# Head sums of attention: from a matmul that stacks them to transfers and GpSimd additions, with the last value batch kept whole

## The diff under test

The block of a head in `v_unit` has 16 columns of values and 16 columns of ones, so that `pv` holds the sum of probabilities in 16 rows, one beside each feature. TensorE's stack product and ScalarE's copy of its result are gone. Instead SyncE issues eight transfers a unit, each from 16 rows of `pv_sb` (2 KB a row) to all 128 partitions of `o_in` (512 bytes each), which lays the queries over the partitions as well; GpSimd adds the four partial sums in two additions, VectorE inverts 128 sums on each partition, GpSimd multiplies, and SyncE stores the rows of features to DRAM. After the last unit SyncE loads these rows, already transposed, and TensorE multiplies them by Wout with no transposes and no copies. The last value batch of a unit runs whole in the slot behind chunk 2 of the next step (tile 5) instead of in halves behind chunks 2 and 3, and ScalarE copies `pv` after tile 5 instead of after tile 7. The input `c_stack` and its load are gone.

```diff
-VCOL = 32
-O_COLS = QT * VCOL
+VCOL = 2 * D
+GROUPS = P // VCOL
+QG = P // D
+QW = QB // QG
...
+def exp_item(step, j):
+
+    return j if isinstance(step, int) and step == UNITS - 1 else j + (1 if j >= AUX_ITEM else 0)
...
+        o_rows = nc.dram_tensor("o_rows", (H, D, S), F32).ap()
...
-        o_sum = sb("o_sum", [P, QT, D + 1])
-        inv_sum = sb("inv_sum", [P, QT])
+        o_in = sb("o_in", [P, 2, GROUPS, QW])
+        o_pairs = sb("o_pairs", [P, 2, 2, QW])
+        o_sum = sb("o_sum", [P, 2, QW])
+        inv_sum = sb("inv_sum", [P, QW])
+        o_out = sb("o_out", [P, QW])
...
-        oT = sb("oT", [P, 2, KH, P])
+        oT = wide[:, :, :].rearrange("p t e -> p (t e)").rearrange("p (k s) -> p k s", k=KH)
...
+            def load_sums(s):
+
+                wait_alone(sp, pairs_summed, s - 1, sp_turns)
+                wait_alone(sp, pv_copied, s, sp_turns)
+                for g in range(GROUPS):
+                    for part in range(2):
+                        row = g * VCOL + part * D
+                        sp.dma_start(o_in[:, part, g, :], pv_sb[row:row + D, :]).then_inc(sums_loaded, 16)
+
+            def store_rows(s):
+
+                wait_alone(sp, o_scaled, s, sp_turns)
+                u = s - 1
+                head = u >> 3 if isinstance(u, int) else (u >> 3) & 15
+                sp.dma_start(o_rows[bass.ds(head, 1), :, bass.ds((u & 7) * QB, QB)].rearrange("h d q -> (h d) q"),
+                             o_out[:, :]).then_inc(o_stored, 16)
+
+            def step(i, t, exp=True, ahead=True, first=False, sums=True):
...
                         load_unit(s + 1, 1 - t, LOW, b_loaded[1 - t])
+                    if sums:
+                        load_sums(s)
                     wait_alone(sp, st_taken, aux_item(s) + 1, sp_turns)
                     for n in range(SHIFTS):
                         sp.dma_start(queries[SHIFT_AT + n:SHIFT_AT + n + 1, 1 - t, :].rearrange("a (q c) -> a q c", q=QT),
                                      max_rows[n * QT:(n + 1) * QT, 1 - t, :]).then_inc(b_loaded[1 - t], 16)
-
-
-            step(-1, 1, first=True)
-            step(0, 0, first=True)
+                    if sums:
+                        store_rows(s)
...
+            load_sums(UNITS - 1)
+            store_rows(UNITS - 1)
+
+            def load_rows(b):
+                wait(sp, o_stored, DMA * (UNITS - NQB + b + 1))
+                for k in range(KH):
+                    sp.dma_start(oT[:, k, b * QB:(b + 1) * QB],
+                                 o_rows[k * QG:(k + 1) * QG, :, b * QB:(b + 1) * QB].rearrange("h d q -> (h d) q")).then_inc(oT_loaded[b], 16)
+
+            for b in range(NQB - 1):
+                load_rows(b)
+            load_sums(UNITS)
+            store_rows(UNITS)
+            load_rows(NQB - 1)
...
-            def aux(s, maxima, sums):
+            def turn_maxima(s):
                 slot = 0 if isinstance(s, int) and s == -1 else (1 + AUX_ITEM) % STBUFS
                 score_slot(aux_item(s))
-                if sums:
-                    pe_wait(pv_copied, s)
-                    for qt in range(QT):
-                        last = nc.tensor.matmul(st[:, slot, qt * VCOL:(qt + 1) * VCOL], pv_sb[:, qt * P:(qt + 1) * P],
-                                                stack[:, :], start=True, stop=True)
-                if maxima:
-                    pe_wait(parts_ready, s + 2)
-                    last = nc.tensor.transpose(st[:, slot, O_COLS:O_COLS + P // 2].bitcast(F16)[0:SHIFTS * QT, 0:P],
-                                               max_parts[:, :], identh[:, :])
-                last.then_inc(st_full, 1)
+                pe_wait(parts_ready, s + 2)
+                nc.tensor.transpose(st[:, slot, 0:P // 2].bitcast(F16)[0:SHIFTS * QT, 0:P],
+                                    max_parts[:, :], identh[:, :]).then_inc(st_full, 1)
...
-                        if b < 0 and prev:
+                        if b < 0 and prev and j < LAST_AT:
                             pv_batch(s - 1, 1 - t, NBATCH + b, half)
-
-            step(-1, 0, exp=False, prev=False, aux_max=False, aux_sum=False)
+                        if j == LAST_AT and prev:
+                            pv_batch(s - 1, 1 - t, NBATCH - 1, 0)
+                            pv_batch(s - 1, 1 - t, NBATCH - 1, 1)
...
-            pe_wait(st_taken, item_base(UNITS))
-            pe_wait(pv_copied, UNITS)
-            for qt in range(QT):
-                last = nc.tensor.matmul(st[:, 1, qt * VCOL:(qt + 1) * VCOL], pv_sb[:, qt * P:(qt + 1) * P],
-                                        stack[:, :], start=True, stop=True)
-            last.then_inc(st_full, 1)
-
-            def project(n):
-                wait(pe, ot_copied, n + 1)
-                wait(pe, proj_added, n - 1)
+
+            for n in range(TILES):
+                pe.wait_ge(oT_loaded[n // QT], KH * DMA)
+                wait(pe, proj_added, n - 3)
                 for k in range(KH):
-                    last = nc.tensor.matmul(bank(2 + n % 2)[:, 0:E], oT[:, n % 2, k, :], wout_sb[:, k, :],
+                    last = nc.tensor.matmul(bank(n % 4)[:, 0:E], oT[:, k, n * P:(n + 1) * P], wout_sb[:, k, :],
                                             start=(k == 0), stop=(k == KH - 1))
                 last.then_inc(proj_ready, 1)
-
-
-            for n in range(TILES):
-                wait(pe, ot_copied, n - 1)
-                if n == 0:
-                    pe.wait_ge(out_scaled, UNITS)
-                for k in range(KH):
-                    last = nc.tensor.transpose(bank(n % 2)[:, k * P:(k + 1) * P], attn_out[:, n, k * P:(k + 1) * P], ident[:, :])
-                last.then_inc(ot_ready, 1)
-                if n:
-                    project(n - 1)
-            project(TILES - 1)
...
             def copy_pv(s):
                 wait(act, pv_done, NBATCH * s)
-                if not (isinstance(s, int) and s < 2):
-
-                    wait(act, st_full, item_base(s - 1) + AUX_ITEM + 1)
+                wait(act, sums_loaded, O_LOADS * (s - 1))
                 nc.scalar.activation(pv_sb[:, :], pv[:, :], ACT.Copy).then_inc(pv_copied, 1)
-            def aux(s, t, n, slot, maxima, sums):
-
-                wait(act, st_full, n + 1)
-                if sums:
-                    wait(act, out_scaled, s - 1)
-                    o_block = st[:, slot, 0:O_COLS].rearrange("p (q v) -> p q v", q=QT)[:, :, 0:D + 1]
-                    last = nc.scalar.activation(o_sum[:, :, :], o_block, ACT.Copy)
-                if maxima:
-                    if not (isinstance(s, int) and s < 1):
-                        wait(act, b_loaded[1 - t], B_LOADS * ((s + 1) >> 1))
-                    last = nc.scalar.activation(max_rows[:, 1 - t, :], st[:, slot, O_COLS:O_COLS + P // 2].bitcast(F16)[0:SHIFTS * QT, 0:P],
-                                                ACT.Copy)
-                last.then_inc(st_taken, 1)
-
-            def step(i, t, prev=True, aux_max=True, aux_sum=True):
+            def copy_maxima(s, t):
+
+                wait(act, st_full, aux_item(s) + 1)
+                if not (isinstance(s, int) and s < 1):
+                    wait(act, b_loaded[1 - t], B_LOADS * ((s + 1) >> 1))
+                slot = 0 if isinstance(s, int) and s == -1 else (1 + AUX_ITEM) % STBUFS
+                nc.scalar.activation(max_rows[:, 1 - t, :], st[:, slot, 0:P // 2].bitcast(F16)[0:SHIFTS * QT, 0:P],
+                                     ACT.Copy).then_inc(st_taken, 1)
+
+            def step(i, t, prev=True, turn=True):
                 s = 2 * i + t
                 for j in range(KT):
-                    if j == AUX_ITEM:
-                        aux(s, t, aux_item(s), (1 + AUX_ITEM) % STBUFS, aux_max, aux_sum)
-                    item = j + (1 if j >= AUX_ITEM else 0)
+                    if j == AUX_ITEM and turn:
+                        copy_maxima(s, t)
+                    item = exp_item(s, j)
                     wait(act, st_full, item_base(s) + item + 1)
                     wait(act, pv_done, NBATCH * s + j // BATCH + 1 - PBUFS // BATCH)
                     nc.scalar.activation(probs[:, j % PBUFS, :], st[:, (1 + item) % STBUFS, :], ACT.Exp, scale=0.25).then_inc(st_taken, 1)
-                    if j == BATCH + PV_AT + 2 and prev:
+                    if j == LAST_AT and prev:
                         copy_pv(s)
...
             copy_pv(128)
-            aux(128, 0, item_base(UNITS), 1, False, True)
-
-            for n in range(TILES):
-                act.wait_ge(ot_ready, n + 1)
-                wait(act, proj_ready, n - 1)
-                nc.scalar.activation(oT[:, n % 2, :, :].rearrange("p k s -> p (k s)"), bank(n % 2)[:, 0:KH * P], ACT.Copy).then_inc(ot_copied, 1)
...
             def invert(s):
-                wait(dve, st_taken, aux_item(s) + 1)
-                nc.vector.reciprocal(inv_sum[:, :], o_sum[:, :, D]).then_inc(inv_ready, 1)
+                wait(dve, o_summed, s)
```

(105 more changed lines are left out.)

## The computation

```python
xn = layernorm(x)                                   # (1, 4096, 256)
q, k, v = split(xn @ Wqkv)                          # 16 heads, 16 features each
attn = softmax(q @ k.T / sqrt(16))                  # per head, 4096 x 4096
a = (attn @ v).reshape(1, 4096, 256) @ Wout
e = argmax(xn @ wr)                                 # one expert a token
y = gelu(xn @ w1[e]) @ w2[e]
out = x + a + y
```

## Where the time went without the edit

| | before |
|---|---|
| time, median of 3 (lowest to highest) | 3110.71 us (3109.51 to 3111.7) |
| the profiled execution: its time, its span | 3109.28 us, 3107.4 us |
| PE busy over the span | 2964.5 us (95%) |
| DVE busy | 2504.2 us (81%) |
| ACT busy | 2436.4 us (78%) |
| POOL busy | 428.1 us (14%) |
| in 1500 to 1522 us: PE, DVE, ACT, POOL busy | 21.59, 20.83, 20.15, 2.36 us |
| in 2700 to 3107 us: PE, DVE, ACT, POOL busy | 381.24, 61.70, 101.58, 97.07 us |
| granted TensorE clock, share of full speed, mean | 0.988 |

### Its profile

How to read it: one execution, slowest core, us unless ns; L and a number is a source line. 1 busy time by engine, 2 the same in 40 slices (tenths; PEclk the granted TensorE clock), 3 DMA queues, 4 the chain that set the end, 5 groups by cost and what they waited for, 6 DMA issues and landing times. The chain is left out here.

```text
span 3107.4 us, 99055 instructions
## 1 busy us (share of the span) xinstructions
PE 2964.5 (95%) x27826; PEld 1262.1 (41%) x27826; DVE 2504.2 (81%) x2663; ACT 2436.4 (78%) x4786; POOL 428.1 (14%) x1275
## 2 busy tenths in 40 slices
PE   6989999999999999999999999999999999989998
PEld 3423333333333333333333333333333333378887
DVE  5699999999999999999999999999999999321111
ACT  5268898898988998888898898988888898822221
POOL 0001111111111111111111100011111111013231
PEclk9889999999999999999999999999999999999999
DMA  6212222222222222222221111111112122135553
GB/s 195 74 30 46 46 46 46 46 46 46 45 45 41 43 43 46 46 46 46 46 46 46 45 45 41 43 43 46 46 46 46 46 46 46 70 114 212 210 205 128
DMA packets 90445, 204.62 MB, mean 66 GB/s; under 512 B 30881, under 2 KB 68007, under 8 KB 72231
## 3 DMA queue, kind: packets, MB, share of 16 engines
q1 hardware_dynamic: 83498, 187.89, 24.7%
q0 software_dynamic: 6912, 16.28, 1.5%
HBM read 182.59 MB, written 22.85 MB: 66 GB/s over the span
## 5 line engine op out<-in xcount | busy, mean ns | idle before, releaser
L828 DVE TENSOR_REDUCE chunk_max<-ring 128x1 f32<-128x1024 f32 x2048 | 2364.8, 1214 | 172.4 <-PE ring L480 166.1
L700 ACT ACTIVATE big<-st 128x512 f32<-128x512 f32 x4096 | 2190.6, 596 | 159.3 <-PE st L471 101.3
L512 PE MATMUL pv<-big,v_unit 128*32 128x256 f32 x16384 | 1310.1, 391 | 66.4 <-POOL v_unit L961 46.2
L480 PE MATMUL ring<-keys,queries 48*128 48x512 f16 x4096 | 1256.6, 385 | 13.7 <-DVE chunk_max L828 11.3
L471 PE MATMUL st<-queries,keys 51*128 51x512 f16 x4096 | 1256.7, 382 | 10.6 <-issue 8.5
L471 PEld LDWEIGHTS st<-queries,keys 51*128 51x128 f16 x4096 | 340.7, 93 | 890.3 <-issue 794.6
L512 PEld LDWEIGHTS pv<-big,v_unit 128*32 128x32 f32 x16384 | 326.5, 108 | 705.8 <-issue 692.1
L480 PEld LDWEIGHTS ring<-keys,queries 48*128 48x128 f16 x4096 | 352.2, 93 | 54.8 <-DVE chunk_max L828 42.9
L990 POOL TENSOR_TENSOR wide<-o_sum,inv_sum 128x64 f32 (+1 forms) x128 | 37.5, 293 | 1710.6 <-DVE inv_sum L835 1698.5
L727 ACT ACTIVATE big<-ring,b_sb 128x256 f32<-128x256 f32 x184 | 77.0, 470 | 241.4 <-PE ring L603 241.4
L603 PE MATMUL ring<-big,v_all 128*128 128x256 f32 x736 | 164.7, 382 | 0.8 <-DVE big L919 0.8
(11 more groups left out here) (107 smaller groups left out, 906.2 us busy)
## 6 DMA issues: line engine op xcount, KB each, us to landing
keys<-k_parts SPq DMA_DIRECT2D x256, 256.0 KB
v_all<-w SPq DMA_DIRECT2D x46, 1024.0 KB, 7.1
keys<-k_parts SPq DMA_DIRECT2D x256, 128.0 KB
queries<-q_parts SPq DMA_DIRECT2D x256, 32.0 KB
queries<-max_rows SPq DMA_DIRECT2D x384, 1.0 KB
x_sb<-x SPq DMA_DIRECT2D x4, 1024.0 KB, 9.7
token_rows<-wide SPq DMA_DIRECT2D x4, 1024.0 KB, 4.6
q_parts<-wide SPq DMA_DIRECT2D x32, 128.0 KB
```

Of the source, the lines that this page charges most:

```text
L480: ins = nc.tensor.matmul(ring[:, c % 2, half, :], queries[0:SPLIT_ROWS, t, qt * P:(qt + 1) * P], keys[0:SPLIT_ROWS, t, kc * KCHUNK + half ...
L512: last = nc.tensor.matmul(pv[c:c + VCOL, lo:hi], v_unit[:, t, j, :], probs[:, j % PBUFS, lo:hi], start=(j < 4 and half == 0), stop=(j >= K ...
L700: nc.scalar.activation(probs[:, j % PBUFS, :], st[:, (1 + item) % STBUFS, :], ACT.Exp, scale=0.25).then_inc(st_taken, 1)
L828: nc.vector.tensor_reduce(chunk_max[:, t, c // NKC, c % NKC:c % NKC + 1], ring[:, c % 2, :, :].rearrange("p a b -> p (a b)"), axis=X_AXIS, ...
```

## Measured

The edit saved 2.2% of the run time.

| | before | after |
|---|---|---|
| time, median of 4 | 3110.11 us | 3042.77 us (3040.45 to 3044.82) |
| ratio after / before | | 0.9783, 95% interval 0.9766 to 0.9800 |
| the profiled execution: time, span | 3109.28, 3107.4 us | 3040.45, 3038.6 us |
| end of the last value matmul to the end of the span | 394.75 us | 397.3 us |

The kernel is 67.3 us faster. The last row is worked out from the traces: the last value matmuls end at 2710.28 + 2.37 us before and at 2638.93 + 2.37 us after. So all of the gain lies ahead of that point, 71.4 us by these two traces, and 2.6 us of it are lost behind it.

A forecast was written before the change was run, and what follows sets the result against it. VectorE nearly full, held up by TensorE: 20.05 us less 1.43 of gaps plus 0.15 plus 0.25 gives 19.0, 0.83 under the mean, 105 us over 126 units. Predicted 3005 us, 8 in 10 between 2962 and 3060.

The forecast's parts named there:

- The main cause of the gain: Mid-unit, eight stack-product matmuls (1.08 us) leave TensorE; VectorE's 0.99 us idle time there was to close.
- What sets the unit: Through attention VectorE is nearly full and TensorE holds it up; neighbouring units take 19.60 and 20.05 us.
- The batch kept whole: Last value batch, undivided, delays chunk 3 by 0.64 us; about 0.7 us of second ring buffer room hides most.
- VectorE's first gap: First half of the longer unit: VectorE's 0.44 us idle shrinks, as the last value batch ends one slot earlier.
- The reciprocal: New on VectorE in each unit, over 128 columns; estimated 0.15 us more than the 0.17 us over 4.
- The transfers: Eight a unit, 5.2 us of SyncE issue, landing some 13 us in; the total wanted at 16 to 17 us.
- The strongest way to a slower kernel: Sums queue behind key loads, VectorE waits some 2 us every unit, about 3250 us; slower had chance 0.07.
- The end: After the last unit transposes go, but earlier row loads and the last sums' longer trip offset this: nothing gained.
- the middle: After the middle of each unit, VectorE idles 0.99 us for TensorE's scores; the change was to close this.
- gaps that stay: Some 0.25 us of VectorE idle time left in the longer unit, at no stated place.

## Review

### Why the prediction was right, and where a term was mis-sized

The forecast was faster, 3005 us, with 2962 to 3060 us as the range; the kernel took 3042.77 us, faster by 67.3 us where 105 us was forecast.

**The main cause of the gain.** The stack product, eight matmuls that take 1.08 us together in the middle of each unit, left TensorE's stream. With that product and the copy of its result left out of the kernel before in 124 units, and nothing else changed, the time was 3009.96 us, 101.0 us less. The forecast named this cause. It had no price for it on TensorE and took VectorE's idle time there, 0.99 us, less 0.25 us a unit that it let stay; on TensorE the two half batches of values around the middle start 1.44 us apart where they were 2.27 us, 0.83 us less in each unit.

**What sets the unit.** The forecast said that TensorE holds VectorE up. For the kernel before that held. In the kernel after VectorE holds TensorE up too, at every second boundary of units, as the reciprocal below shows. And the forecast summed VectorE's gaps, 0.99 and 0.44 us, as if closing them were the gain. Such a gap can close while TensorE's wait only moves to another place. The sum that comes out is TensorE's own. Its program repeats a slot sixteen times in a unit, scores and then a half batch of values, and undisturbed a slot takes 1.107 us; beyond that two units took 4.2 us before and 3.1 us after.

**The batch kept whole: the step that failed.** The forecast counted VectorE's first gap, 0.44 us in every second unit, as closed and gained, because the last value batch of a unit, kept whole, ends earlier. It said that little of the delay by this double batch would show, since the two buffers of scores for VectorE (`ring`) give 0.7 us of room. It looked at one of two sets of buffers. The ring's room did not cover the delay in full (scores for VectorE start 0.33 us late there), and the three buffers of scores for ScalarE (`st`) ran out as well: ScalarE waits for the end of the double batch, copies `pv` for 0.60 us, does tile 6 only then, and TensorE's scores of tile 9 wait for the buffer that tile 6 frees. From the double batch to the next one 0.7 to 0.8 us is lost, against 0.51 and 0.70 us lost there before. With the batch in halves again and all else as after, the kernel took 3032.78 us, 10.0 us less; with the whole batch alone in the kernel before it took 3114.98 us, no gain (ratio 1.0009, 0.9999 to 1.0019). With ScalarE's copy of `pv` cut from 512 to 64 columns in the kernel after it took 3006.14 us, 36.6 us less, and the interval behind the double batch was 0.28 us shorter in each unit, which shows that the copy is in the chain. In halves TensorE waits near there too, for this copy or for the value columns from GpSimd, so that undoing the batch brings 10.0 us and not more.

**The reciprocal: a term that was mis-sized.** The forecast had it grow by 0.15 us, a guess that no row stood behind, over 128 columns. It has 64 columns and takes 0.546 us; it grew by 0.38 us. Cut to 4 columns in 124 units of the kernel after, the time is 3016.31 us, 26.5 us less. The full 0.38 us in every unit would be 47 us. It is little more than half, because at every second boundary of units, the one with the branch of its program loop, TensorE is late by 0.5 us anyway and VectorE's delay hides behind that; at the other TensorE's slot shrinks by 0.34 us with the short reciprocal. In full, 0.15 us in 126 units would have cost 19 us, so this miss is under 8 us. The Trainium skill, in "VectorE: DVE Perf Modes", section "First, the fixed hardware budget", says that a reciprocal runs as an iterated divide with a repeat count of 8 on VectorE. The trace agrees in kind: 60 more columns cost 0.379 us, 6.3 ns a column, where the maximum over 1024 columns takes about 1.1 ns a column (6.88 us for six).

**The transfers: in time, as forecast.** The forecast had the sums ready 15 us into the unit and wanted at 16 to 17 us. Each transfer lays 16 rows of 2 KB over 128 partitions, 256 bytes on each (64 columns, and not the 512 bytes that the section on the change gives); SyncE needs 0.65 to 0.70 us to issue one, where the forecast took 0.65 us from transfers of another shape. SyncE issues the eight transfers from 1512.50 to 1518.10 us, GpSimd's total stands at 1521.18 us, and VectorE takes it at 1523.37 us (SyncE's and GpSimd's timelines of the kernel after):

```profile
1512.50 5.60 SPq L364 DMA_DIRECT2D o_in<-pv_sb  x8
```

```profile
1519.81 0.73 POOL L996 TENSOR_TENSOR o_pairs<-o_in 128x256 f32<-128x256 f32 x1 [8.53 <-DMA o_in<-pv_sb]
1520.72 0.46 POOL L998 TENSOR_TENSOR o_sum<-o_pairs 128x128 f32<-128x128 f32 x1 [0.18 <-POOL o_pairs L996]
```

There are 2.2 us to spare. In one unit within 300 to 2600 us VectorE waited for the total, 0.5 us, the one in which SyncE also fetches the list of slots (at 1486.86 us, ahead of the key loads and the transfers of the sums). The strongest way to a slower kernel, 2 us of waiting in every unit, did not come.

**The end: nothing gained, as forecast, by a way not foreseen.** 32 transposes and copies are gone, but from the last value matmul to the last addition of the projection it is 40 us both times (2712.65 to 2753.07 us before, 2641.30 to 2681.37 us after). TensorE projects four tiles and then stands for 9.95 us: VectorE's additions come behind its last reciprocal, which waits for the last unit's sums, whose transfers SyncE issues behind 8.30 us of issuing row loads.

```profile
2641.23 3.72 PE L606 MATMUL ring<-wout_sb,wide 128*128 128x256 f32 x16
2654.90 26.02 PE L606 MATMUL ring<-wout_sb,wide 128*128 128x256 f32 x112 [9.95 <-DVE x_sb L925]
```

That another order there would help was not tried.

**The sum.** 101.0 us for the product, less 10.0 us for the batch kept whole, less 26.5 us for the reciprocal, is 64.5 us; measured were 67.3 us. What is left over for the transfers, GpSimd's additions and the end together is 2.8 us, too small to be split, and the three terms were measured in different surroundings, so that they need not add up to the last microsecond. Beside these stand the forecast's own terms over 126 units: the middle, 0.99 us less the 0.25 us of gaps that stay (the forecast did not say where; here all of it is put to the middle), 93 us gained; VectorE's first gap, 0.44 us in 63 units, 28 us gained; the reciprocal, 19 us lost. (They make 102 us; the forecast's 105 us has rounding in it.) The middle came out 8 us better and the reciprocal 8 us worse, which cancels by luck. The 28 us that the batch kept whole should have gained came as a loss of 10 us: these 38 us are about the whole distance between 105 and 67 us.

### What to carry to other kernels

When three engines are each nearly full, count what a change does in the stream of the engine that the others wait for: take the distance between two like instructions in it, and put every excess over the undisturbed distance to a place. Closing a gap of a fed engine says little. Before work is bunched, look at every buffer between the engines, not only the one beside the engine that you watch; and when a small operation changes shape, take its price per column from the trace, and not from another operation.

### What the runs showed of the hardware

- VectorE's reciprocal took 0.167 us on 4 columns and 0.546 us on 64: about 6.3 ns a column. That is between five and six times what a maximum costs for a column (six over 1024 columns in 6.88 us).
- One transfer from 16 partitions of 2 KB to 128 partitions of 256 bytes took SyncE 0.65 to 0.70 us to issue (eight in 5.16 and 5.60 us), and 2.2 us to land (median from issue). They share the queue with the loads of keys and still were in time.
- At the boundary of units with the branch of TensorE's program loop two half batches start 1.55 to 1.61 us apart and not 1.107 us, in both kernels (medians 1.60 and 1.59 us). At the other boundary of the kernel before, which has no branch, it is 1.13 us. What part of this is the branch and what the handling of registers and waits around it, no run shows.
